# Second attention layer: scores and maxima as pairs of 64-row tiles in two banks, then each step's values

## The edit

Qh1 holds each pair once, and the two heads are told apart by the half of the array's rows: a score or maximum matmul contracts 64 rows, and its partner takes the other 64 rows and writes the next bank. A step's four score matmuls have 256 columns each and are issued together; then come the maximum, the values of the step before, and the rest. A maximum step covers a pair of heads and one block of 512 keys, and one more VectorE operation for each group combines the two blocks. The first group's maxima are eight double steps over two pairs of banks (the three score banks and the values' bank). There are four probability buffers where there were two. The query restack (rq1) writes one copy where it wrote two. Some value projections (v1), k1 and the store stand elsewhere in the list.

```diff
@@ -58,6 +58,7 @@
 LATE0 = 6
 LAG2 = 2
 LEAD1 = 4
+PROBS1 = 4
 
 
 C_BQ0, C_BK0, C_SAQ, C_SAK, C_CQ, C_CK, C_G1, C_B1, C_G2, C_B2, C_G3, C_B3, C_SAV, C_CV, C_F1 = range(0, 30, 2)
@@ -114,29 +115,28 @@
         plan += {4: [("x1", 3)], 5: [("rstd", 0, 0, TPB), ("ones", 0)], 6: [("norm", 0, 0, TPB)]}.get(u, [])
 
     plan += [("x1", last - 1), ("pv0", last), ("q1", 0), ("k1", 0, 0), ("out0", last), ("x1", last), ("stats", 0, TPB, NT)]
-    plan += [("rq1", 0), ("q1", 1), ("rk1", 0, 0), ("rk1", 0, 1), ("rstd", 0, TPB, NT)] + halves(0, (0, 1))
+    plan += [("rq1", 0), ("q1", 1), ("rk1", 0, 0), ("rk1", 0, 1), ("rstd", 0, TPB, NT)] + halves(0, (0,))
     plan += [("norm", 0, TPB, NT), ("ones", 1), ("k1", 0, 1), ("v1", 0), ("rq1", 1), ("rk1", 0, 2), ("store", "k1", 0, 1)]
-    plan += halves(0, (2, 3, 4)) + [("t1", 1, 0), ("t1", 1, 1), ("v1", 1), ("rk1", 0, 3), ("v1", 2), ("k1", 1, 0)]
-
-    plan += halves(0, (5, 6, 7)) + [("load", "k1", 0, 1), ("v1", 3), ("rk1", 1, 0), ("rk1", 1, 1)] + halves(1, (0, 1, 2))
-    plan += [("k1", 1, 1)] + halves(1, (3,)) + [("store", "k1", 1, 1), ("rk1", 1, 2), ("rk1", 1, 3)] + halves(1, (4, 5, 6, 7))
-    plan += [("least1",)]
+    plan += halves(0, (1,)) + [("t1", 1, 0), ("t1", 1, 1), ("v1", 1)] + halves(0, (2,)) + [("rk1", 0, 3), ("v1", 2)]
+    plan += halves(0, (3,)) + [("k1", 1, 0), ("load", "k1", 0, 1), ("v1", 3), ("rk1", 1, 0), ("rk1", 1, 1), ("v1", 4)]
+
+    plan += halves(1, (0, 1)) + [("v1", 5)] + halves(1, (2,)) + [("v1", 6)] + halves(1, (3,)) + [("least1", 0)]
+    plan += [("k1", 1, 1), ("rk1", 1, 2), ("store", "k1", 1, 1), ("rk1", 1, 3)]
     maxes = [("max1", m // MAXES1, m % MAXES1) for m in range(MAXES1, NQUAD * MAXES1)]
-    plan += [("v1", 4), maxes[0], ("v1", 5), ("rows1", 0), ("load", "k1", 1, 1), ("v1", 6), maxes[1]]
-    plan += [("fill", 2, maxes[2]), maxes[2], ("fill", 2, maxes[3]), maxes[3]]
-    more = {0: [("v1", 7)], 1: [("rq1", 2)], 2: [("rq1", 3)], **{5 + n: [("fetch", "late", n)] for n in range(5)},
+    plan += [maxes[0], ("rows1", 0), maxes[1], ("v1", 7), ("load", "k1", 1, 1)]
+    for m in range(2, LEAD1):
+        plan += [("fill", 3, maxes[m]), maxes[m]]
+    more = {0: [("rq1", 2)], 2: [("rq1", 3)], **{5 + n: [("fetch", "late", n)] for n in range(5)},
             11: [("fetch", "w1", 0)], 12: [("fetch", "w1", 1)], 13: [("fetch", "w2")], 21: [("split1", 0)], 22: [("split1", 1)],
             25: [("v2",)], 26: [("k2", 0)], 27: [("k2", 1)], 28: [("mask", 0), ("split2", 0)], 29: [("mask", 1), ("split2", 1)]}
     for t in range(UNITS1 + 1):
         g, kt = divmod(t, KT)
-        if t < UNITS1:
-            plan += [("s1", t, 0)] + maxes[LEAD1 + t:LEAD1 + t + 1] + [("s1", t, 1)]
-        if t:
-            plan += [("pv1", t - 1)]
-        if kt == KT - LEAD1 + 1 and g + 1 < NQUAD:
-            plan += [("rows1", g + 1)]
-        if kt == 1 and g:
-            plan += [("out1", g - 1)]
+        plan += [("s1", t, s) for s in range(2)] if t < UNITS1 else []
+        for m in maxes[LEAD1 + t:LEAD1 + t + 1]:
+            plan += [m] + ([("least1", m[1])] if m[2] == MAXES1 - 1 else [])
+        plan += [("pv1", t - 1)] if t else []
+        plan += [("rows1", g + 1)] if kt == KT - LEAD1 + 1 and g + 1 < NQUAD else []
+        plan += [("out1", g - 1)] if kt == 1 and g else []
         plan += more.get(t, [])
     plan += [("warm", "out1", 3), ("out1", NQUAD - 1), ("warm", "ta1", 3)]
     plan += [("ta1", c) for c in range(KC)] + [("warm", "o1", 3)]
...
@@ -249,7 +249,7 @@
         ownT = sb("ownT", [P, 2, KC, OWN])
 
         QK = [sb(f"QK{n}", [P, PAIRS, BLK], F32R) for n in range(NB)]
-        Qh1 = sb("Qh1", [P, 2, PAIRS, OWN], F32R)
+        Qh1 = sb("Qh1", [P, PAIRS, OWN], F32R)
         Kc = sb("Kc", [P, HEADS * CTX], F32R)
 
         Q2 = sb("Q2", [P, KC, OWN])
@@ -262,8 +262,8 @@
         below2 = Vst1[:, :, :, :].rearrange("p t h c -> p t (h c)")[:, :, 0:QUAD * CTX]
         Vst2 = sb("Vst2", [P, HEADS, VCOLS])
         prob0 = sb("prob0", [P, 2, QUAD, BLK])
-        prob1 = sb("prob1", [P, 2, QUAD, OWN])
-        hid = prob1[:, :, :, :].rearrange("p a h t -> p (a h) t")
+        prob1 = sb("prob1", [P, PROBS1, QUAD, OWN])
+        hid = prob1[:, 0:FC // QUAD].rearrange("p a h t -> p (a h) t")
         w_2s, hid_s = [QK[n][:, :, :].rearrange("p a t -> p (a t)").rearrange("p (s f n) -> p s f n", s=PARTS, f=FC)
                        for n in range(NB)]
         pvT = sb("pvT", [P, 2, BLK])
@@ -272,7 +272,7 @@
         bup = sb("bup", [P, FC])
 
         na = {k: sb(f"na{k}", [P, 2, 2, n, i]) for k, n, i in ((0, 2, TPB), (1, 2, OT))}
-        na_half = sb("na_half", [P, 2, 2, 2, OT])
+        na_half = sb("na_half", [P, 2, NB, 2, 2, OT])
         mp = {k: sb(f"mp{k}", [P, 2, 2 * PARTS * n * i], F32R) for k, n, i in ((0, 2, TPB), (1, 2, OT))}
         mrow = sb("mrow", [2 * PARTS * 2 * TPB, 2, P], F32R)
         rden = sb("rden", [P, 2, TPB, QUAD])
...
@@ -286,9 +286,9 @@
         early = sb("early", [P, 2])
         mark = sb("mark", [P, 24])
 
-        PS = ctx.enter_context(nc.psum_tensor("PS", [P, RING + SBANKS, BLK], FP32))
+        PS = ctx.enter_context(nc.psum_tensor("PS", [P, RING + SBANKS + 1, BLK], FP32))
         ST = PS[:, RING:RING + SBANKS, :]
-        PV = ctx.enter_context(nc.psum_tensor("PV", [P, BLK], FP32))
+        PV = PS[:, RING + SBANKS, :]
 
         in_first, in_second, in_third, in_v0, in_b0, in_b, in_sa, in_late, in_w1, in_w2 = [
...
@@ -335,19 +335,23 @@
                     continue
                 bank += bank % 2 if wide else 0
                 if in_scores(w):
-                    BANKS[w] = [RING + len(EARLY) % SBANKS]
+                    if kind == "half1":
+                        first_bank = RING + (w[1] * MAXES1 // NB + w[2]) % 2 * 2
+                        BANKS[w] = [first_bank, first_bank + 1]
+                    else:
+                        BANKS[w] = [RING + len(EARLY) % SBANKS]
                     EARLY.append(w)
                 else:
                     BANKS[w] = [(bank + n) % RING for n in range(2 if wide else 1)]
                     bank = (BANKS[w][-1] + 1) % RING
                 BEFORE[w] = [holder[n] for n in BANKS[w] if n in holder]
-                for n in BANKS[w]:
-                    holder[n] = w
                 if kind == "s2":
                     READ[w] = (below2_ready, w[1] * OT + w[2] + 1)
                 else:
                     reads[reader] += 1
                     READ[w] = (act_read if reader == "act" else dve_read, reads[reader])
+                for n in BANKS[w]:
+                    holder[n] = READ[w]
             if kind in SPLITS:
                 SPLIT_NO[w] = len(SPLIT_NO)
                 if w not in RESTACKED:
...
+        def step_of(w):
+
+            if w[0] == "half1":
+                return 0, w[1], w[2] // OT, w[2] % OT
+            return w[1], w[2] % NB, w[2] // NB // OT, w[2] // NB % OT
 
...
@@ -627,20 +638,21 @@
                     return ins
                 if kind in ("max1", "half1"):
 
-                    g, (h, i) = w[1] if kind == "max1" else 0, divmod(w[2], OT)
-                    pair = 2 * g + h // 2
-                    blocks = range(NB) if kind == "max1" else (w[1],)
+                    g, tb, n, i = step_of(w)
+                    pair = 2 * g + n
                     if kind == "half1":
                         pe.wait_ge(exp_done, UNITS0 * QUAD)
+                        pe.wait_ge(pv_out, UNITS0)
                     pe.wait_ge(*READ["rq1", pair // 2])
-                    for n, tb in enumerate(blocks):
-                        if g < NQUAD // KC:
-                            pe.wait_ge(*READ["rk1", tb, pair])
-                        else:
-                            pe.wait_ge(loaded[f"k1_{tb}_1"], 16 * 2)
-                            pe.wait_ge(loaded[f"ones_{tb}"], 16 * 2)
-                        ins = mm(ps[:, n * BLK:(n + 1) * BLK], Qh1[:, h % 2, pair, i * P:(i + 1) * P], QK[tb][:, pair, :],
-                                 start=True, stop=True)
+                    if g < NQUAD // KC:
+                        pe.wait_ge(*READ["rk1", tb, pair])
+                    else:
+                        pe.wait_ge(loaded[f"k1_{tb}_1"], 16 * 2)
+                        pe.wait_ge(loaded[f"ones_{tb}"], 16 * 2)
+
+                    for s in range(2):
+                        r = slice(s * HALF, (s + 1) * HALF)
+                        ins = mm(PS[:, BANKS[w][s], :], Qh1[r, pair, i * P:(i + 1) * P], QK[tb][r, pair, :], start=True, stop=True)
                     return ins
                 if kind in ROWS:
                     k = int(kind[-1])
@@ -669,18 +681,28 @@
                 k = int(kind[-1])
                 if b >= SBANKS:
                     pe.wait_ge(exp_done, b - SBANKS + 1)
-                if kind in ("s0", "s1") and u == 0:
-                    pe.wait_ge(*READ[[x for x in EARLY if x[0] == ("max0" if k == 0 else "half1")][-1]])
+                if u == 0:
```

(93 more changed lines are left out.)

## The computation

```python
# _L0_xattn_ref: cross attention of x (2,1024,256) to ctx (2,77,256), 16 heads of 16
x = softmax(split(x @ Wq + bq) @ split(ctx @ Wk + bk).T * 16**-0.5) @ split(ctx @ Wv + bv) + x
# _L1_xattn_ref: a decoder block on x
qn = layernorm(x, ln1_g, ln1_b)
q, k, v = split(qn @ sa_in_w.T + sa_in_b, 3)
x = x + merge(softmax(split(q) @ split(k).T * 16**-0.5) @ split(v)) @ sa_out_w.T + sa_out_b   # 1024 keys
x = x + cross_attention(layernorm(x), ctx)                                                    # 77 keys
x = x + gelu(layernorm(x) @ w1.T + b1) @ w2.T + b2
```

## Baseline

| what | value |
|---|---|
| measured times | 198.70, 215.25, 198.32 us; median 198.7 us |
| profiled execution | 198.45 us; its span 196.6 us (cores 195.3 to 196.6) |
| busy: PE, PEld, DVE, ACT, POOL | 182.7, 109.3, 114.6, 106.7, 42.2 us |
| granted TensorE clock | 0.998 to 1.0 of full speed on the eight cores |
| score matmuls, second layer (L679) | 64, 26.4 us busy |
| maxima matmuls, second layer (L642) | 64, 22.4 us busy |
| value matmuls (L718) | 352, 31.1 us busy |
| exponentials, second layer (L843) | 64, 598 ns each |
| reductions of 1024 scores (L922, na) | 24, 1224 ns each |
| reductions of 512 scores (L922, na_half) | 16, 681 ns each |
| chain that ended last | PE 68% of the span, DVE 10%, ACT 4% |

### Profiler output for the unedited kernel

One profiled execution on the slowest core, in us unless ns is written; L12 is line 12 of the kernel. 1 busy time (PEld: TensorE's weight loads), 2 busy tenths in 40 slices (PEclk: granted clock), 3 DMA queues, 4 the chain that ended last, 5 costly groups with the idle time before them and its releaser, 6 DMA issues.

```text
span 196.6 us, 3475 instructions; the slowest of 8 cores (195.3 to 196.6 us)
## 1 busy us (share of the span) xinstructions
PE 182.7 (93%) x1105; PEld 109.3 (56%) x1105; DVE 114.6 (58%) x255; ACT 106.7 (54%) x197; POOL 42.2 (21%) x94
## 2 busy tenths in 40 slices
PE   7899999999979999888999999998999989899994
PEld 3366656665436585554654444533535666556994
DVE  6335768667663974687667776830322658445760
ACT  3054327786885594513686776687781128541520
POOL 7001111333351200010010010059360570004000
PEclk9999999999999999999999999999999999999999
DMA  5554820000000034644402850600000000000001
GB/s 122 136 180 124 260 81 3 3 7 6 10 10 3 0 103 98 125 149 97 75 0 81 210 196 12 206 0 5 0 0 3 0 0 0 3 0 2 3 0 53
DMA packets 7912, 11.64 MB, mean 59 GB/s; under 512 B 504, under 2 KB 5048, under 8 KB 7896
## 3 DMA queue, kind: packets, MB, share of 16 engines
q1 hardware_dynamic: 7896, 11.43, 21.6%
HBM read 9.36 MB, written 1.84 MB: 57 GB/s over the span
## 4 chain that ended last, share of the span: by engine, by line
PE 68%; DVE 10%; ACT 4%; issue 2%; DMA 1%; SPq 0%; DVEq 0%; ACTq 0%
PE PV L718 12%; PE PS L679 8%; PE PS L642 7%; PE PS L518 7%; PE PS L523 6%; PE PS L729 4%; PE PS L602 4%; PE PS L654 3%; PE PS L583 3%; PE PS L683 3%; PE PS L590 3%; DVE na L922 3%; PE PS L625 2%; PE PS L528 2%; PE PS L662 2%
## 5 line engine op out<-in xcount | busy, mean ns | idle before, releaser
L843 ACT ACTIVATE prob<-PS 128x512 f32<-128x512 f32 x64 | 36.6, 598 | 13.7 <-PE PS L679 11.5
L922 DVE TENSOR_REDUCE na<-PS 128x1 f32<-128x1024 f32 x24 | 29.2, 1224 | 12.0 <-PE PS L642 11.9
L718 PE MATMUL PV<-prob,Vst 128*32 128x256 f32 (+2 forms) x352 | 31.1, 429 | 1.3 <-DVE prob L896 0.9
L679 PE MATMUL PS<-Qh,QK 128*128 128x512 f32 x64 | 26.4, 442 | 0.7 <-DMA Qh<-mrow 0.7
L1064 POOL CAST mp<-na 128x8 fp32r<-128x8 f32 (+1 forms) x24 | 4.8, 200 | 93.2 <-issue 43.9
L642 PE MATMUL PS<-QK,Qh 128*128 128x512 f32 x64 | 22.4, 431 | 1.9 <-ACT QK L786 0.7
L602 PE MATMUL PS<-parts,sel 128*128 128x512 f32 (+2 forms) x80 | 19.8, 375 | 0.7 <-DVE parts L871 0.7
L767 ACT ACTIVATE parts<-PS,first 128x512 fp32r<-128x512 f32 (+2 forms) x12 | 7.1, 591 | 21.9 <-PE PS L518 21.9
L841 ACT ACTIVATE prob<-PS 77x512 f32<-77x512 f32 x32 | 17.5, 588 | 2.3 <-PE PS L683 1.5
L871 DVE SCALAR_TENSOR_TENSOR parts<-PS,first,parts 128x512 fp32r<-128x512 f32 (+2 forms) x12 | 7.6, 630 | 19.1 <-ACT parts L767 19.0
L729 PE MATMUL PS<-quiet 128*128 128x512 bf16 x57 | 16.3, 421 | 1.2 <-DVE quiet L954 1.2
(11 more groups left out here) (101 smaller groups left out, 279.8 us busy)
## 6 DMA issues: line engine op xcount, KB each, us to landing
k_rows<-parts SPq DMA_DIRECT2D x6, 256.0 KB
QK<-k_rows SPq DMA_DIRECT2D x4, 384.0 KB, 5.9
late<-in_late SPq DMA_DIRECT2D x5, 256.0 KB, 4.6
xT<-in_xT SPq DMA_DIRECT2D x2, 512.0 KB, 5.5
X<-in_x SPq DMA_DIRECT2D x2, 512.0 KB, 7.3
xT<-in_w SPq DMA_DIRECT2D x2, 512.0 KB, 8.0
normedT<-in_w SPq DMA_DIRECT2D x1, 1024.0 KB, 7.0
w_sa<-in_saw SPq DMA_DIRECT2D x1, 768.0 KB, 10.6
```

What stands on the lines that cost most here:

```text
L679: return mm(ps.rearrange("p (s t) -> p s t", s=2), QK[kt // TPB][:, pair, kt % TPB * P:(kt % TPB + 1) * P], Qh1[:, :, pair, :], start=True ...
L718: ins = mm(out, weight, moving, start=(kt == 0), stop=(k != 1 or kt == KT - 1))
L843: ins = act_fn(prob1[:, u % 2, 2 * n:2 * n + 2, :].rearrange("p h t -> p (h t)"), ps, ACT.Exp, scale=SCALE)
L922: return vec.tensor_reduce(dst[:, h % 2, h // 2, i:i + 1], ps, AX.X, ALU.max, negate=True)
```

## On the chip

Faster: a run takes 1.8% less time than it did.

The changed kernel takes 194.88 us (194.81 to 194.97, four executions) against 198.54 us before on the same chip; the ratio is 0.9819, with an interval of 0.98 to 0.9839. One of the four executions of the kernel before, 215.25 us, was in a slower state and is left out of the ratio. The change is faster by 1.8%, 3.7 us, where 9.5 were forecast; the time lies above the range by 0.4 us, and the gain lies within 2%, to which the forecast gave 0.12. The profiled execution's slowest span went from 196.6 to 192.9 us.

A forecast was written before the change was run, and what follows sets the result against it. The prediction took TensorE to set the loop's 1.70 us step and ScalarE to limit it afterwards at 1.38 us; 10 us saved over 32 steps, less 1.5, plus 1.0 ahead of the loop, took 198.7 to 189.2 us, range 185.5 to 194.5.

The forecast's parts named there:

- the range: Whole kernel: 185.5 to 194.5 us around the predicted 189.2 us.
- 8.5 us for the loop: Second layer's loop: 32 steps at 0.32 us less are 10 us, with 1.5 given back for side work and start.
- The mechanism: Score and maximum matmuls: row-half tiles run at the same time, each group taking 0.23 us instead of 0.46.
- 0.32 us saved in each of 32 steps: Second layer's loop: every step shortens from 1.70 to 1.38 us, 10 us in all.
- the 1.38 forecast for all: Loop step period in us, an estimate: ScalarE becomes the limit with 1.30 for two exponentials; values also wait for the second.
- a gain of 1 us ahead of the loop: Before the loop: first maxima lose about 8 x 0.23 us of TensorE time, query copies halve; counted as 1.0 us.
- The rival: Loop: tiles do not overlap or four weight loads cancel the gain; 1.7 us period, about 199 us; within 2%: 0.12.

## Afterwards

### Why the prediction was wrong

The kernel became 3.7 us faster because matmuls on the two halves of the array's rows run at the same time, which gave 7.2 us in the loop of 32 steps on the slowest core, and because the new order of the work ahead of that loop took 3.5 us of it back. The forecast had 8.5 us for the loop and another 1.0 us ahead of it. So 1.3 us of the miss lie in the loop and 4.5 ahead of it.

**The mechanism was right, and it is the main cause of the gain.** The forecast was that matmuls on rows 0 to 63 and on rows 64 to 127 would run at the same time and cut TensorE's work in a step. Two 512-column matmuls of a maximum went from 0.63 to 0.40 us, a loop step with a maximum from 1.70 to 1.25 us, and the loop from 53.9 to 46.7 us. With the full-height matmuls put back into the changed kernel the step was 1.71 us again, the loop 54.8 and the kernel 201.71 us against 194.88; by the ratios to the kernel before, 1.0183 against 0.9819, the overlap is worth 7.2 us.

**The term that was mis-sized: 0.32 us saved in each of 32 steps.** Only 20 steps hold a maximum; the profile before has 24 reductions of such maxima for the 32 steps, four of them ahead of the loop. The other 12 already ran at 1.23 us, below the 1.38 forecast for all, and take 1.25 now: there TensorE's saving turns into a wait for the bank that an exponential frees. From the first to the last of the 12 the times are 16.3 us before and 16.2 after. I read one step from the middle and took it for all. The 1.38 itself was too long: it rested on 1.30 us for a step's two exponentials, of which 0.10 was a pause between them. Back to back they took 1.08, and the 1.25 us are the 0.60 from scores to exponential, one exponential of 0.60 and 0.05 to hand over the bank.

**In the other 20 the saving was larger than forecast but not whole.** 0.45 us for each would be 9.0 us; 7.0 came (37.3 to 30.3). At 1.70 and 1.25 us a step the 20 would take 34.0 and 25.0, so 3.3 us of side work and waits before have become 5.3. The loop as a whole gave 7.2 us where 8.5 were forecast.

**The step that failed outright: a gain of 1 us ahead of the loop.** From the second layer's first projection to the first score matmul it took 32.0 or 32.1 us before and 34.7 to 35.6 after, so 2.7 to 3.5 us were lost. I weighed the shorter matmuls there and not the new order in the same diff. With the old order put back in the changed kernel this stretch took 32.1 us again on every core, and the kernel 192.04 us: by the ratios to the kernel before, 0.9689 against 0.9819, the order alone costs 2.6 us; without that loss the time would have been inside the range. It also shows that the shorter tiles bring nothing there. The order hurts in several ways. The second key block's projection, restack and store stand behind the first group's maxima, so the next maximum waits for the restack, and the first group's rows, which the loop needs, are sent behind a store of 768 KB; with that key block's work moved back among the first group's maxima the stretch was 33.6 or 33.7 us on cores whose clock held. With the row transpose put first and the store behind the row transfer instead, it was 33.5 or 33.6 us on every core, but then the reload of the key rows came late in the loop and the kernel took 197.0 us. TensorE idles meanwhile, and on five of eight cores the granted clock falls to 0.50 for some 3 us, which cost 0.9 us between two cores that had run alike until then. What remains, 1.5 us over the old order, lies in three maxima in a row on one pair of banks, one more filler ahead of each of two, and the places of the value projections; how much each of them costs was not measured.

**The rival.** The rival named in the forecast, tiles that do not overlap or four weight loads that take the time back, did not happen: the matmuls overlapped, and four loads of 64 rows took 0.30 us, beside the running matmuls.

### What to carry to other kernels

Before multiplying a saving by the number of steps, look at a step of each kind: the ones that lack the part made cheaper may already run at the next limit. When a change carries a faster instruction and a new order of issue, cost them apart, and in the new order follow the small transfer on which the next stage waits, with what is sent ahead of it and what stands before it on each engine. Undoing the order alone made the kernel 2.6 us faster than the change as it came.

### What the hardware showed unexpectedly

Two small row transfers (4 KB each) issued right behind a store of 768 KB released TensorE 5.4 us after their issue; issued ahead of the store they cost it no wait at all. In the loop of the changed kernel, with no store ahead of them, the next group's two transfers released it 2.5 us after their issue:

```profile
105.50 1.27 SPq L505 DMA_DIRECT2D Qh<-mrow  x2
...
108.00 0.51 PE L701 MATMUL PS<-Qh,QK 64*128 64x256 f32 x4 [0.31 <-DMA Qh<-mrow]
```

Whether the granted clock falls differs between cores that run the same program: with the changed order five of eight fell to 0.50 in one execution, after TensorE had been busy for 0.84 of 2 us on one of them, and three did not, one of which had been busy for just as little. In the other three executions two to four cores fell. From the first projection to the last score matmul the five cores took 82.2 or 82.3 us and the three 81.2 or 81.3, so a fall costs about 1 us here, and the slowest core sets the time. The Trainium skill, page "TensorE: Matmul & The Clock Gate", section "Part 1: The HAM clock gate (the "warmup" mystery)", says that a gate passes part of a 2.4 GHz clock by how busy the engine has lately been and gives only the half and the full rate; the 0.50 and 1.00 seen here agree.

The matmul of 64 rows is no faster by itself: 512 columns took 386 ns at the least, against 389 for 128 rows. Only the partner that runs beside it makes it cheaper.
